# Mixture-of-experts feed-forward on routed rows: scatter by expert through device memory, one block loop behind the rounds

### What does this kernel compute?

```python
gate_logits = nx @ gate_W                       # nx: 4 x 512 x 128, gate_W: 128 x 8
topk_vals, topk_idx = jax.lax.top_k(gate_logits, 2)
gate_w = jax.nn.softmax(topk_vals, axis=-1)
dense_gates = jnp.sum(jax.nn.one_hot(topk_idx, 8, dtype=nx.dtype) * gate_w[..., None], axis=-2)
moe_out = jnp.zeros_like(nx)
for e in range(8):
    h = jax.nn.gelu(jnp.einsum('bsd,fd->bsf', nx, fc1_w[e]) + fc1_b[e], approximate=False)   # 128 -> 512
    y = jnp.einsum('bsf,df->bsd', h, fc2_w[e]) + fc2_b[e]                                    # 512 -> 128
    moe_out = moe_out + y * dense_gates[..., e:e + 1]
```

### What was edited?

The experts leave the rounds. In each round, ranks are computed from the choice of experts, and each token's normalized row is written twice to a table in device memory (`rows`), in the regions of its two experts, with its gate and its target row behind it: 16 indirect DMAs of 128 rows from GpSimd's queue in a round. What is left of stage D (`x + y` with the gated second bias) goes to a buffer in device memory instead of the output. Weights of all experts are loaded in each round in two transfers, `up` and `down`.

Behind the rounds a new block runs over 39 blocks of 128 rows, enough for the worst division of 4096 rows into eight experts. Each block loads its rows from an address read from a table, VectorE copies the expert's 128x512 up weights and GpSimd its 128x516 down weights and bias out of the resident set, TensorE transposes the rows and makes four up and four down products of 128 columns, ScalarE applies four Gelus of 128 columns, VectorE multiplies by the gate, and an indirect DMA scatters the 128 result rows. At the end the two routed results of each token are loaded and added to the part computed in the rounds, in quarters.

```diff
-EXPERT_SLOTS = 4
+TOP = 2
+TOKENS = BATCH * SEQ
+SLOTS = TOKENS + P
+SPARE = EXPERTS * SLOTS
+BLOCKS = (TOKENS * TOP + EXPERTS * (P - 1)) // P
+ROW = P + 2
+DOWN = FFN + FC
+AHEAD = 6
...
+        def expert_blocks(block):
...
+            @block.sync
...
+                sp.dma_start(rows_dram[SPARE:SPARE + P, :], nothing[:]).then_inc(padded, 16)
+                sp.wait_ge(pads_ready, 1)
+                for e in range(EXPERTS):
+                    row = nc.sync.value_load(numbers[0:1, e:e + 1], min_val=0, max_val=SPARE - P)
+                    sp.dma_start(rows_dram[bass.ds(row, P), :], nothing[:]).then_inc(padded, 16)
+                sp.dma_start(whole, per_partition(part_dram.rearrange("b n d -> (b n) d"))).then_inc(whole_in, 16)
+                sp.wait_ge(blocks_ready, 2)
+                sp.wait_ge(padded, 16 * (EXPERTS + 1))
+                for b in range(BLOCKS):
+                    row = nc.sync.value_load(starts[0:1, b:b + 1], min_val=0, max_val=SPARE)
+                    if b >= AHEAD:
+                        sp.wait_ge(rows_turned, b - AHEAD + 1)
+                        sp.wait_ge(results_ready, b - AHEAD + 1)
+                        sp.wait_ge(targets_ready, b - AHEAD + 1)
+                    sp.dma_start(rows[:, b % AHEAD, :], rows_dram[bass.ds(row, P), :]).then_inc(rows_in[b % AHEAD], 16)
+                for i in range(3):
+                    sp.wait_ge(results_out[i], 16 * ((BLOCKS - 1 - i) // 3 + 1))
+                for q in range(4):
+                    part = slice(q * TOKENS // 4, (q + 1) * TOKENS // 4)
+                    for dst, first in ((low, 0), (high, TOKENS)):
+                        sp.dma_start(dst[:, part], per_partition(routed_dram[first:first + TOKENS, :])[:, part]).then_inc(routed_in[q], 16)
...
+            @block.tensor
+            def _(pe):
+                for i in range(BLOCKS + 3):
+                    if i < BLOCKS:
+                        pe.wait_ge(rows_in[i % AHEAD], 16 * (i // AHEAD + 1))
+                        if i >= 2:
+                            pe.wait_ge(inputs_ready, i - 1)
+                        nc.tensor.transpose(turned[i % 2][:, 0:P], rows[:, i % AHEAD, 0:P], ident).then_inc(rows_turned, 1)
+                    b = i - 2
+                    if 0 <= b < BLOCKS:
+                        pe.wait_ge(inputs_ready, b + 1)
+                        pe.wait_ge(up_ready, b + 1)
+                        if b >= 2:
+                            pe.wait_ge(hidden_ready, b - 1)
+                        for n in range(FC):
+                            last = nc.tensor.matmul(hidden[b % 2][:, n * P:(n + 1) * P], w1[:, b % 2, n * P:(n + 1) * P], xT[:, b % 2, :],
+                                                    start=True, stop=True)
+                        last.then_inc(hidden_made, 1)
+                    b = i - 3
+                    if 0 <= b < BLOCKS:
+                        pe.wait_ge(hidden_ready, b + 1)
+                        pe.wait_ge(down_ready, b + 1)
+                        if b >= 2:
+                            pe.wait_ge(results_ready, b - 1)
+                        for n in range(FC):
+                            last = nc.tensor.matmul(made[b % 2][:, 0:P], hid[:, b % 2, n * P:(n + 1) * P], w2[:, b % 3, n * P:(n + 1) * P],
+                                                    start=(n == 0), stop=(n == FC - 1))
+                        last.then_inc(results_made, 1)
+
+            @block.scalar
+            def _(act):
+                for b in range(BLOCKS):
+                    act.wait_ge(hidden_made, b + 1)
+                    act.wait_ge(down_ready, b + 1)
+                    if b >= 2:
+                        act.wait_ge(results_made, b - 1)
+                    for n in range(FC):
+                        last = nc.scalar.activation(hid[:, b % 2, n * P:(n + 1) * P], hidden[b % 2][:, n * P:(n + 1) * P], ACT.Gelu,
+                                                    bias=w2[:, b % 3, FFN + n:FFN + n + 1])
+                    last.then_inc(hidden_ready, 1)
+
+            @block.vector
...
+                for i in range(BLOCKS + 4):
+                    if i < BLOCKS:
+                        e = nc.vector.value_load(experts[0:1, i:i + 1], min_val=0, max_val=EXPERTS - 1)
+                        if i >= 2:
+                            dve.wait_ge(hidden_made, i - 1)
+                        v.tensor_copy(w1[:, i % 2, :], up[:, bass.ds(e, 1), :].rearrange("p a n -> p (a n)")).then_inc(up_ready, 1)
+                        dve.wait_ge(rows_turned, i + 1)
+                        v.tensor_scalar(xT[:, i % 2, :], turned[i % 2][:, 0:P], w("ln2w"), w("ln2b"), ALU.mult, ALU.add).then_inc(inputs_ready, 1)
+                    b = i - 4
+                    if 0 <= b < BLOCKS:
+                        dve.wait_ge(results_made, b + 1)
+                        if b >= 3:
+                            dve.wait_ge(results_out[b % 3], 16 * (b // 3))
+                        v.tensor_scalar(result[:, b % 3, :], made[b % 2][:, 0:P], rows[:, b % AHEAD, P:P + 1], None, ALU.mult
+                                        ).then_inc(results_ready, 1)
...
+            @block.gpsimd
+            def _(pool):
+                g = nc.gpsimd
+                pool.wait_ge(blocks_ready, 2)
+                for i in range(BLOCKS + 4):
+                    if i < BLOCKS:
+                        e = nc.gpsimd.value_load(experts[0:1, i:i + 1], min_val=0, max_val=EXPERTS - 1)
+                        if i >= 3:
+                            pool.wait_ge(results_made, i - 2)
+                        g.tensor_copy(w2[:, i % 3, :], down[:, bass.ds(e, 1), :].rearrange("p a n -> p (a n)")).then_inc(down_ready, 1)
+                        pool.wait_ge(rows_in[i % AHEAD], 16 * (i // AHEAD + 1))
+                        if i >= AHEAD:
+                            pool.wait_ge(results_out[(i - AHEAD) % 3], 16 * ((i - AHEAD) // 3 + 1))
+                        g.tensor_copy(targets[:, i % AHEAD:i % AHEAD + 1], rows[:, i % AHEAD, P + 1:ROW]).then_inc(targets_ready, 1)
+                    b = i - 4
+                    if 0 <= b < BLOCKS:
+                        pool.wait_ge(results_ready, b + 1)
+                        pool.wait_ge(targets_ready, b + 1)
+                        g.indirect_dma_start(routed_dram, bass.IndirectOffsetOnAxis(targets[:, b % AHEAD:b % AHEAD + 1], 0), result[:, b % 3, :], None,
+                                             bounds_check=TOP * TOKENS - 1, oob_is_err=False).then_inc(results_out[b % 3], 16)
...
-                        for e in range(EXPERTS):
-                            if e + 1 < EXPERTS:
-                                up(e + 1)
-                            for n in range(FC):
-                                pe.wait_ge(*S.emptied(("D f1", e, n)))
-                            fc2 = experts[:, e % EXPERT_SLOTS, FFN:].rearrange("p (c d) -> p c d", c=FC)
-                            tokens(st, ("D f2", e), lambda t: [(st.hid[:, e % 2, n, t * P:(t + 1) * P], fc2[:, n, :])
-                                                               for n in range(FC)])
-                            yield ("D e", e)
...
+                        link(v.tensor_copy(st.offs[:, 0, :], taken[:]))
+                        for t in range(TILES - 1):
+                            link(v.tensor_tensor(st.offs[:, t + 1, :], totals[:, t, :], st.offs[:, t, :], ALU.add))
...
+                        link(v.tensor_tensor(st.mine, st.mine, st.gates[:, None, :, :].broadcast_to(mine), ALU.mult))
+                        v.tensor_reduce(st.rows[:, :, :, P], st.mine, X_AXIS, ALU.add).then_inc(st.row_gates.sem, 1)
...
+                        pool.wait_ge(*st.row_gates.done("D"))
+                        for t in range(TILES):
+                            for i in range(TOP):
+                                g.indirect_dma_start(rows_dram, bass.IndirectOffsetOnAxis(st.slots[:, i, t:t + 1], 0), st.rows[:, i, t, :], None,
+                                                     bounds_check=SPARE - 1, oob_is_err=False).then_inc(scattered, 16)
+                        if st.index == STREAMS - 1:
+                            pool.wait_ge(scattered, 16 * STREAMS * TOP * TILES)
+                            g.tensor_scalar(token[:], token[:], float(STREAMS * SEQ), None, ALU.add)
```

More of the change, by code:

```diff
@@ L1 @@
 from contextlib import ExitStack
+from itertools import islice
 import concourse.bass as bass
@@ L7 @@
 F32 = mybir.dt.float32
+U32 = mybir.dt.uint32
+I32 = mybir.dt.int32
 ACT = mybir.ActivationFunctionType
@@ L23 @@
 FC = FFN // P
-EXPERT_SLOTS = 4
+TOP = 2
[6 more added lines that the diff above has]
+AHEAD = 6
+DOWN_AT = 6144
 TOPK = 6
@@ L136, with __init__ @@
 class Stream:
-    def __init__(self, index, sem, sb, psum):
+    def __init__(self, index, nc, stack, sem, sb, psum):
         self.index = index
@@ L210, in __init__ @@
         self.top = sb("top" + s, [HEADS, 24])
-        self.hid = region[:, 0:2 * FC * SEQ].rearrange("p (a c n) -> p a c n", a=2, c=FC)
```

(208 more changed lines are left out.)

18 lines of the change are left out of this document (11 added, 7 removed).

### What did one profiled run look like?

The page is one execution under the profiler, slowest core; times in us unless marked ns, Lnnn a source line. Parts: engine busy times, 40 slices in busy tenths (PEclk is TensorE's granted clock), DMA queues, the critical chain, the costliest instruction groups (busy, mean ns, idle before and its releaser), DMA issues. The chain is left out here.

```text
span 1435.8 us, 22667 instructions
## 1 busy us (share of the span) xinstructions
PE 1175.1 (82%) x8504; PEld 729.1 (51%) x8504; DVE 746.0 (52%) x2220; ACT 561.3 (39%) x1416; POOL 337.7 (24%) x440
## 2 busy tenths in 40 slices
PE   5877877787886889899858778778788868898997
PEld 3553564465534333566635535645565433345666
DVE  6877835863436932411267787348534369323112
ACT  2644653554111046333236346445631110463332
POOL 4016503621302024000040174135213020240000
PEclk9998999998887989899969989998988868998999
DMA  5001101100001000000040011021000010000100
GB/s 180 2 2 30 24 1 68 29 16 1 18 0 59 1 1 1 1 30 30 15 156 2 1 30 24 1 74 31 9 1 18 5 55 1 1 2 0 30 30 15
DMA packets 15823, 35.78 MB, mean 25 GB/s; under 512 B 4192, under 2 KB 8288, under 8 KB 14944
## 3 DMA queue, kind: packets, MB, share of 16 engines
q1 hardware_dynamic: 15712, 34.29, 7.6%
HBM read 25.78 MB, written 1.05 MB: 19 GB/s over the span
## 5 line engine op out<-in xcount | busy, mean ns | idle before, releaser
L428 PE MATMUL ps<-normal,place 128*128 128x512 f32 x384 | 193.6, 643 | 0.0
L438 PEld LDWEIGHTS ps<-place,region 128*128 128x128 f32 x1472 | 169.7, 192 | 15.8 <-issue 14.4
L438 PE MATMUL ps<-place,region 128*128 128x128 f32 x1472 | 170.5, 275 | 0.0
L428 PE MATMUL ps<-place,hT 128*128 128x512 f32 x224 | 123.9, 680 | 28.5 <-DVE normal L1161 26.7
L1002 ACT ACTIVATE region<-ps,place 128x512 f32<-128x512 f32 x128 | 88.0, 687 | 128.6 <-PE ps L428 125.9
L1392 DVE SCALAR_TENSOR_TENSOR y<-ps,gates,y 128x128 f32<-128x128 f32 x128 | 36.0, 344 | 183.1 <-PE ps L438 183.1
L428 PEld LDWEIGHTS ps<-normal,place 128*128 128x128 f32 x384 | 72.1, 206 | 93.2 <-issue 50.0
L1434 POOL TENSOR_SCALAR small<-mv 128x4 f32<-128x4 f32 x32 | 7.4, 230 | 469.2 <-DVE mv L1040 469.2
L1481 POOL TENSOR_TENSOR rn<-rn,mhalf 128x8 f32<-128x8 f32 x64 | 112.4, 1756 | 5.3
L831 ACT ACTIVATE probs<-probs,nm 128x77 f32<-128x77 f32 x256 | 88.5, 347 | 61.4 <-DVE nm L1132 61.1
L419 PE MATMUL ps<-cs,probs 128*77 128x128 f32 (+1 forms) x512 | 78.9, 290 | 31.7 <-ACT probs L859 20.2
(11 more groups left out here) (215 smaller groups left out, 2077.2 us busy)
## 6 DMA issues: line engine op xcount, KB each, us to landing
place<-experts_in SPq DMA_DIRECT2D x16, 512.0 KB, 3.9
region<-region SPq DMA_DIRECT2D x56, 130.0 KB, 2.3
place<-weights SPq DMA_DIRECT2D x4, 1668.0 KB, 11.4
place<-constants SPq DMA_DIRECT2D x2, 2048.0 KB, 7.6
wt<-weights SPq DMA_DIRECT2D x2, 640.0 KB, 6.1
place<-weights SPq DMA_DIRECT2D x2, 600.0 KB, 3.8
x<-x_in SPq DMA_DIRECT2D x4, 256.0 KB, 3.6
cs<-constants SPq DMA_DIRECT2D x2, 512.0 KB, 5.1
```

Source lines behind the costliest of these rows:

```text
L428: last = nc.tensor.matmul(bank[0:rows, 0:cols], lhsT, rhs, start=(i == 0), stop=(i == len(terms) - 1))
L438: last = nc.tensor.matmul(bank[:, t * cols:(t + 1) * cols], lhsT, rhs, start=(i == 0), stop=(i == len(pairs) - 1))
```

### What were the times without the change?

| | value |
|---|---|
| median of three runs | 1436.32 us |
| the profiled execution: time, span | 1437.38 us, 1435.8 us |
| TensorE busy, share of the span | 1175.1 us, 82% |
| VectorE busy | 746.0 us, 52% |
| ScalarE busy | 561.3 us, 39% |
| GpSimd busy | 337.7 us, 24% |
| mean granted TensorE clock, share of full speed | 0.911 |
| chain that ended last | TensorE 30%, VectorE 10%, ScalarE 3%, GpSimd 3% |

### Did it help?

Run time went down by 4.9%.

The changed kernel takes 1367.35 us (median of four runs, 1367.01 to 1369.92) against 1436.26 us. The ratio is 0.9506, with a 95% interval of 0.9461 to 0.955: faster by 69 us, where 31 us were forecast. The time lies inside the stated range of 1365 to 1465 us, but near its lower end, and the gain is more than double the one forecast.

The account below looks back on a forecast made before the run. The prediction took TensorE to bound the experts' stretch and GpSimd to pace the new block loop. From 1436 us it took 180 us off the rounds and added 150 us for the loop, about 1405 us, range 1365 to 1465 us.

Parts of the forecast that it names:

- the stretch of the experts: In each of two rounds, about 124 us bound by TensorE, busy 104.52 of 106 us at full clock; nearly all goes.
- The rounds: Up to the end of both rounds: about 90 us off each, 180 us in all, ending near 1340 instead of 1430.
- the items of the forecast: End of a round behind the gates: ranks some 6 us, 16 unhidden scatters 21 us, 4 us for the last to land.
- The start of the block: Before the block loop: block tables, pads and first rows, 12 us.
- The pace of the loop: In the block loop GpSimd sets the pace: 39 blocks and four steps of filling at 2.9 us, 125 us.
- the itemized sum: Whole kernel: 1436 - 180 for the rounds + 150 for the block loop with its start and end, about 1405 us.
- the tail: Behind the block loop: last scatter, loads, eight additions of 0.68 us and the output, 15 us.
- Its own figure for TensorE: Per block of the loop: eight products at 0.227 us and a transpose, 2.1 us.
- Its closing reason: Block loop: a quarter of the dense products is left, but the gain shrinks, cut into short pieces on the slowest engine.
- The way to the other side: Slow scatters and address reads, or half TensorE clock: block 4.2 us, round scatter 2 us, about 1480 us; slower by over 1% 0.22.

### Why was the prediction too cautious?

**The direction and its reason hold, and this is the main cause.** The forecast said that the stretch of the experts was TensorE's at full clock and that taking it out of the rounds would pay for what the routing adds. With one of eight dense experts left, the kernel before took 1234.8 us instead of 1436.3 us, so all eight cost about 230 us (an estimate, 8/7 of 201.5 us). The changed kernel took 1367.35 us, so routing gives back some 161 us of that: 121.5 us behind the rounds (126.3 us from the last scatter to the end, less the 4.85 us for the output that the kernel before also had), and the rest, about 20 us a round, in the rounds. The gain of 69 us is the difference.

**The rounds: 9 us too cautious, and 5 us counted twice.** The forecast took 180 us off the time up to the end of the last round, with scatters at 1.3 us each that nothing hides. The trace has 1.28 us from one scatter to the next, and issuing each one twice made each round 20.4 us longer from its gates to its end, so size and exposure were right. The kernel before ended its last expert at 1430.95 us; the changed kernel has its last scatter in at 1241.9 us. That is 189 us, 9 us more than forecast. The part missed is overlap: the first stream's scatters start at 1219.35 us while the second stream's ranks are still computed, and the last row lands 2.4 us after its issue begins, so a round ends 26.5 us behind the first stream's gates, where the items of the forecast added up to 31. The other 5 us are not a saving. The kernel before needed 4.85 us from its last expert to the end of the span, for the output; the forecast left them in its 1436 us and counted the output again among the 15 us behind the loop.

**The start of the block: 6.5 us too hopeful.** 12 us were put down for tables, pads and first rows. From 1241.9 to the first transpose at 1260.4 us are 18.5 us: a barrier, then eight pad stores with an address read before each, one behind the other on SyncE over 8 us, then the first address and load.

**The pace of the loop: the step that failed.** The forecast gave GpSimd 2.5 to 3 us per block, an estimate without a row behind it, and let it set the pace at 2.9 us, 125 us with filling. Measured, its copy takes 0.62 us, the small copy 0.19 us and the scatter 0.99 us, and short gaps lie between them: 1.9 us from one copy to the next where it doesn't wait. It was busy 59.9 of the 84.3 us from the first transpose to the last. The loop took 84.3 us and 9.3 us more to the end of the last scatter, 93.6 us instead of 125. This term alone is 31 of the 40 us by which the itemized sum was off; with the rounds' 9 us, the 5 us counted twice, the start's -6.5 us and the tail's 1 us (14.2 us, 15 forecast) that is the whole difference between -28 and -67.6 us of span. The forecast rounded the -28 to -31 us in giving 1405 us. Its own figure for TensorE, 2.1 us a block, would have given 90 us for the loop, near the 93.6 us, but by chance: TensorE needs 1.89 us a block where it does not wait, and the rest was a wait that the forecast did not have. Its closing reason, a gain that shrinks on the slowest engine, fails with the same step: per block GpSimd was about level with TensorE, not slower. (The 39 blocks also hold 30% of the dense rows, 4992 of 16384, not a quarter.)

**What set the pace in its place was a wait between buffers.** The gate sits in the loaded row, so a row buffer comes free only when its block's result is made; with six buffers, the rows of a block are there 4.4 us (mean) after the transpose two blocks earlier, and TensorE waits ahead of every second transpose. With eight row buffers the kernel took 1352.89 us, with 1.84 us a block and TensorE 97% busy in the loop; with five it took 1451.72 us (one run), with 4.44 us a block. Neither changes what GpSimd has to do, so GpSimd as the pace of the changed kernel is ruled out. With eight buffers GpSimd, too, hardly waits any more; its step is then about 1.9 us, a microsecond less than forecast. The forecast had counted the work of every engine and not followed any buffer around.

**The way to the other side did not come.** It needed a block of 4.2 us through slow scatters, slow address reads or TensorE's clock at half. Scatters were 0.99 us, and the clock was 0.98 of full speed in the loop although TensorE had pauses. But a block of that length was within reach: with five row buffers a block took 4.44 us, the clock fell to 0.77 in the loop, and the time was about 15 us above the kernel before. The cause there was the buffer, not slow scatters or address reads.

### What carries over to other kernels?

Dropping work that the gates make zero is worth what the dense stretch costs on the path, less the routing's own serial parts; put a price on each of those apart: scatters nobody hides, tables, pads, filling, draining. For a new loop, add up each engine's work per step, and then follow each buffer from its load to the last read that frees it and back, and divide the time of that circle by the number of steps it spans: here the circle of 4.44 us spans one step with five row buffers and two with six, and a step took 4.44 and 2.22 us with the same work on every engine. With eight buffers it spans four, which would allow 1.1 us (an estimate), so TensorE's own 1.89 us a step set the pace; by the same count seven buffers would do, which was not tried. A small field that rides in a large buffer (the gate in the row) keeps the large buffer until the field is read.

### What did the runs show of the hardware?

An indirect scatter of 128 rows of 520 bytes occupied GpSimd for 0.97 us (median, 1.41 us at most) and started every 1.28 us when several followed each other, with 16 scatters in a round and with 32 alike; it landed after 2.3 us (median). The Trainium skill, in "DMA: Bandwidth & Descriptors", section "Anatomy of one DMA — SWDGE (gpsimd) path", gives a fit of 2.0 us plus the bytes at 436 GB/s, an estimate of 2.15 us for 66,560 bytes; the traces' 2.3 us are close to it. So in a series the landing costs once, and the issue every time.

TensorE's clock was lower where it paused more. In the 84 us of the loop with 11 us free it was granted 0.98; with eight row buffers 0.96 over 75 us. Both windows begin after TensorE had been idle for 36 us, and the start is what they lack: from 1260 to 1265 us it was granted 0.58 with six buffers and 0.50 with eight, and from 1270 to 1330 us 1.00 with both, with six although TensorE was busy for only 51.1 of these 60 us. With five buffers, busy 107.6 of 170 us, it was granted 0.77, and there a down product of one block took 1.91 us in some turns and 1.06 us in others:

```profile
1292.32 1.91 PE L516 MATMUL ps<-region 128*128 128x128 f32 x8
...
1296.85 1.06 PE L516 MATMUL ps<-region 128*128 128x128 f32 x8
```

Reading an address from SBUF into a register was short: VectorE's read stands in the chain with 0.30 us of a turn of 4.74 us.
